# Two residual convolutions with group norms: tiles of TensorE, precision of the first convolution and where y's squares are read

### What does this kernel compute?

```python
# layer 0
g = group_norm(x)                                  # 8 groups of 2 channels, eps 1e-5, no affine
route = softmax(g.mean(axis=(2, 3)) @ fc_w.T + fc_b)
kernels = einsum('bn,noihw->boihw', route, w_experts)
y = x + conv3x3(reflect_pad(g), kernels[b]) + bias0
# layer 1
v = group_norm(y)
scale = max(abs(v)) / 128                          # over all images
q = round(clip(v / scale, -127, 127))
out = y + conv3x3(zero_pad(q), weight_int8) * (scale * scale_weight) + bias1
```

### What was edited?

The first convolution takes float32 x as it lies, with float32 weights (rstd and the residual's identity are folded into them). A partition now holds a channel of one row of a pair of rows; four such pairs share the height. Each chunk takes 96 float32 matmuls of 32 rows x 32 columns of weights over 512 pixels, in two halves, `tops` and `bottoms`, of 48; TensorE waits for all of a half before the next. The second convolution takes 144 such bfloat16 matmuls for each chunk, in four phases of 36, with a wait for all matmuls of a phase before the next. `high`, `low`, the padding operations of GpSimd and the split of weights are gone. x is held in a ring of 20 chunks, so that four chunks of the next image can be loaded and measured before the image ends. The sum of y is worked out from sums of x; ScalarE takes one copy and one square of 2048 columns, both from PSUM, in place of two of 1024 each. All 256 chunks go to `mid`; the first image is read back in the first stage's last image.

```diff
-        xs = sb("xs", [P, KC, CW], f32)
-        hl = sb("hl", [P, 2, RING * SLOTS, WP], f16)
+        xs = sb("xs", [P, SLOTS, G * WP])          # SLOTS = KC + 4, WP = W + 2, G = 4, T = 32
-                def inner(u, h, opens, done):
-                    for t in range(2):
-                        for i, (w_, part) in enumerate(((w16, 0), (w16, 1), (w16low, 0))):
-                            for odd in range(2):
...
-                def outer(u, h, opens):
...
+                def tops(k, odd):
+                    for dx in range(3):
+                        for a in range(G):
+                            for r in range(G):
+                                if k == 0 and a == 0 and r == 0:
+                                    rows = ends_x[:, odd, 0, :]
+                                else:
+                                    rows = rows_of(k, odd)[quadrant(r), a, :]
+                                at = (k % 2 * G + r) * W
+                                made = nc.tensor.matmul(acc[quadrant((a + r) % G), at:at + W], w32[quadrant(r), odd, dx * T:(dx + 1) * T],
+                                                        rows[:, dx:dx + W], start=(dx == 0), stop=False)
+                                if dx == 2:
+                                    made.then_inc(tops_done, 1)
+                def bottoms(k, odd):                # the same over the rows below, into bank (r - 1) % G
...
+                                if dx == 2:
+                                    made.then_inc(conv_done, 1)
...
+                        pe.wait_ge(square_done, n + (AHEAD - 1))
+                        settled()
+                        tops(k, odd)
+                        if k == 0 or (k >= KC - 2 and left > 0):
+                            pe.wait_ge(square_done, n + AHEAD)
+                        if k == 0:
+                            centres(b)
+                        if k == KC - 2 and left > 0:
+                            group_means(b + 1)
+                        if k == KC - 1 and left > 0:
+                            mean_sums(b + 1, 1 - odd)
+                        pe.wait_ge(tops_done, 16 * n + 16)
+                        settled()
+                        bottoms(k, odd)
...
+                    act.wait_ge(conv_done, 16 * n + 16)
+                    nc.scalar.activation(y[:, k % 2, :], acc[:, k % 2 * CW:(k % 2 + 1) * CW], ACT.Identity,
+                                         bias=y_bias[:, odd:odd + 1]).then_inc(y_done, 1)
+                    act.wait_ge(range_done, n + (AHEAD - 1))
+                    nc.scalar.activation(squared[:, k % 2, :], acc[:, k % 2 * CW:(k % 2 + 1) * CW], ACT.Square, bias=square_bias[:, bass.ds(b, 1)],
+                                         accum_out=squares[:, bass.ds(n, 1)]).then_inc(square_done, 1)
...
+                    for phase in range(G):
+                        if phase > 0:
+                            pe.wait_ge(phase_done, 12 * G * n + 12 * phase)
+                            settled()
+                        for dx in range(3):
+                            for r in range(G):
+                                bank = (r + phase) % G
+                                far = (r + 2) % G
+                                cell(r, bank, phase, dx, r, bank, u, dx == 2)
...
```

More of the change, by code:

```diff
@@ L10 @@
 P = 128
-R = P // C
-Q = 4
-KC = H // (R * Q)
+T = 32
+G = 4
+KC = H // (2 * G * G)
 N = B * KC
-CW = Q * W
+CW = G * W
+WP = W + 2
+SPARE = 4
+SLOTS = KC + SPARE
 RING = 4
[L17 to L21, removed]
 LEAD = 4
@@ L25, with conv_preact_pair @@
 ROUND = 1.5 * 2 ** 23
+AHEAD = 4
 AHEAD1 = 7
 EPS = 1e-5
-WARM = 40
-WCOLS = 6 * P
+TAPS = 6 * T
+TAPS1 = 9 * T
 PER_PART = KC * CW
+HALF = CW // 2
+ENTRIES = KC * G
+EARLY = 12 * G
+CORNER = LEAD * G
 SETUP_LINKS = 3
[L32 to L38, removed]
+IMAGE_LINKS = 24
+def conv_preact_pair(nc, x, ends, w_experts, fc, columns, w_int8, consts, out):
+    f32, bf16 = mybir.dt.float32, mybir.dt.bfloat16
     ALU = mybir.AluOpType
@@ new lines, in conv_preact_pair @@
+        cst = sb("cst", [P, 5 * P + TAPS + 3 * C])
+        avg_group, ones, ident, avg_four, repeat = (cst[:, i * P:(i + 1) * P] for i in range(5))
+        centre = cst[:, 5 * P:5 * P + TAPS]
+        place_of = cst[:, 5 * P + TAPS:].rearrange("p (k c) -> p k c", k=3)
+        fcw = sb("fcw", [P, E, C])
+        cols = sb("cols", [P, E + 7])
+        fcb, bias0, bias1, scale_w = cols[:, 0:E], cols[:, E:E + 1], cols[:, E + 1:E + 2], cols[:, E + 2:E + 3]
+        row_mask = cols[:, E + 3:E + 7].rearrange("p (t s) -> p t s", t=2)
@@ new lines, in conv_preact_pair @@
+        ones_row = sb("ones_row", [1, P])
+        minus_half = sb("minus_half", [P, C + 1])
+        half_power = sb("half_power", [P, B])
+        quarter = sb("quarter", [P, 2, 3])
+        sign = sb("sign", [P, 2])
+        bn = sb("bn", [P, 2, ENTRIES, 6])
+        diff = sb("diff", [P, 2, ENTRIES, 2])
+        st_early, st_late, st = (sb(name, [P, 2]) for name in ("st_early", "st_late", "st"))
+        spread = sb("spread", [P, 3, C])
+        gs = sb("gs", [P, 3 * (C + 1)])
+        group_mean, group_square = gs[:, 0:C + 1], gs[:, C + 1:2 * (C + 1)]
@@ new lines, in conv_preact_pair @@
+        channel_mean = gs[:, 2 * (C + 1):2 * (C + 1) + C]
+        own_mean = gs[:, C:C + 1]
+        mean_square = sb("mean_square", [P, C + 1])
+        var = sb("var", [P, C + 1])
+        rstd = sb("rstd", [P, C + 1])
+        own_rstd = rstd[:, C:C + 1]
+        off_mean = sb("off_mean", [P, C])
+        votes = sb("votes", [P, E, C])
+        ballots = sb("ballots", [P, E, C + 1])
+        logit = sb("logit", [P, E])
+        top = sb("top", [P, 1])
+        expo = sb("expo", [P, E])
+        esum = sb("esum", [P, 1])
@@ new lines, in conv_preact_pair @@
+        minus_mean = sb("minus_mean", [P, B])
+        square_bias = sb("square_bias", [P, B])
+        squares = sb("squares", [P, N])
+        maxs = sb("maxs", [P, N])
+        tot = sb("tot", [P, 2, B])
+        grp = sb("grp", [P, B])
+        root = sb("root", [P, B])
+        var1 = sb("var1", [P, B])
+        rstd1 = sb("rstd1", [P, B])
+        reach = sb("reach", [P, B])
+        q_scale = sb("q_scale", [P, B])
+        q_bias = sb("q_bias", [P, B])
+        peak = sb("peak", [P, 1])
@@ L223, in _ @@
                     sp.sem_inc(mid_out[u], 16)
-                with sp.Fori(0, KC // RING) as j:
-                    for u in range(RING):
-                        load_x(0, j * RING + u, u, j)
+                for i in range(KC):
+                    load_x(0, i, 0)
                 sp.dma_start(we[:], w_experts).then_inc(experts_in, 16)
[L229 to L233, removed]
@@ L281, in _ @@
-                image(B - 2, 1)
-                image(B - 1, 0)
-                for u in range(2):
-                    sp.wait_ge(mid_out[u], 16 * ((N - KC) // 2 + 1))
-                def step1(b, late, j, u, loads):
-                    n = b * KC + j * RING + (u + late * KC)
-                    sp.wait_ge(out_done, 2 * n + 2 + AHEAD)
-                    sp.dma_start(out[b, j * RING + u], xs[:, j * RING + u, :]).then_inc(out_sent[u], 16)
+                load_ends(0, 0)
+                load_ends(1, 1)
@@ new lines, in _, with image @@
+                for i in range(LEAD):
+                    load_x(1, i, 1)
+                def image(b, odd, left):
+                    for k in range(KC):
+                        n = b * KC + k
+                        if left > 1 or (left == 1 and k < KC - LEAD):
+                            sp.wait_ge(conv_done, 16 * n + 16)
+                            if k < KC - LEAD:
+                                load_x(b + 1, k + LEAD, 1 - odd)
+                            else:
+                                load_x(b + 2, k - (KC - LEAD), odd)
+                                if k == KC - 1:
+                                    load_ends(b + 2, odd)
+                        elif left == 0:
+                            if k < 2:
+                                sp.wait_ge(mid_out[k], 16 * (KC // 2 + 1))
+                            sp.wait_ge(conv_done, 16 * n + 16)
+                            sp.dma_start(xs[:, k, 0:CW], mid[k]).then_inc(first_in, 16)
+                        sp.wait_ge(y_done, n + (1 + AHEAD))
+                        sp.dma_start(mid[n], y[:, k % 2, :]).then_inc(mid_out[k % 2], 16)
@@ new lines, in _, with step1 @@
+                with sp.Fori(0, B // 2 - 1) as g:
+                    image(2 * g, 0, 2)
+                    image(2 * g + 1, 1, 2)
+                image(B - 2, 0, 1)
+                image(B - 1, 1, 0)
+                for u in range(2):
+                    sp.wait_ge(mid_out[u], 16 * (N // 2 + 1))
+                def step1(b, j, u, loads):
+                    n = b * KC + j * RING + u
+                    sp.wait_ge(out_done, 2 * n + (2 + AHEAD))
+                    sp.dma_start(out[b, j * RING + u], xs[:, j * RING + u, 0:CW]).then_inc(out_sent[u], 16)
@@ L410, in _, with image @@
```

(220 more changed lines are left out.)

917 lines of the change are left out of this document (267 added, 650 removed).

### What does the profiler show before the change?

How to read it: one execution, slowest core, us unless ns; L and a number is a source line. 1 busy time by engine, 2 the same in 40 slices (tenths; PEclk the granted TensorE clock), 3 DMA queues, 4 the chain that set the end, 5 groups by cost and what they waited for, 6 DMA issues and landing times.

```text
span 3606.2 us, 66157 instructions
## 1 busy us (share of the span) xinstructions
PE 3509.9 (97%) x22310; PEld 1515.7 (42%) x22310; DVE 3268.5 (91%) x3484; ACT 2189.7 (61%) x2609; POOL 638.9 (18%) x1526
## 2 busy tenths in 40 slices
PE   4999999999999999999999998999999999999999
PEld 1444444444444444444444443444444444444444
DVE  8999999999999999999999966888888888988988
ACT  2777777787787787777787784333333333333332
POOL 1233233233233233223233230000000000000000
PEclk7999999999999999999999999999999999999999
DMA  6766766666676676676676501899999999999998
GB/s 269 269 243 244 270 241 248 261 251 249 252 256 247 242 268 255 234 275 247 236 273 251 222 0 59 334 387 387 388 387 388 388 390 388 388 390 386 389 391 331
DMA packets 144874, 1043.35 MB, mean 289 GB/s; under 512 B 16464, under 2 KB 17488, under 8 KB 17744
## 3 DMA queue, kind: packets, MB, share of 16 engines
q1 hardware_dynamic: 144848, 1043.01, 76.4%
HBM read 522.33 MB, written 520.09 MB: 289 GB/s over the span
## 4 chain that ended last, share of the span: by engine, by line
PE 85%; DVE 5%; issue 4%; ACT 2%; POOL 2%; DMA 1%; DVEq 0%; ACTq 0%; POOLq 0%; SPq 0%
PE acc L699 37%; PE acc L551 31%; PE acc L567 15%; DVE w L810 1%; PE acc L704 1%; ACT hl L424 1%; ACT squared L448 1%; DMA xs<-in_x 1%; DVE maxs L901 1%; DVE bn L760 1%; POOL w L364 1%; ACT y L444 1%; DVE w16both L818 0%; DVE route L807 0%; PE acc L686 0%
## 5 line engine op out<-in xcount | busy, mean ns | idle before, releaser
L551 PE MATMUL acc<-hl,w16both 128*128 128x512 f16 x6144 | 1387.2, 380 | 12.3 <-ACT squared L448 12.3
L699 PE MATMUL acc<-hl,w 64*128 64x512 bf16 (+1 forms) x8832 | 1371.5, 377 | 0.0
L524 ACT ACTIVATE y<-xs,q_bias,q_scale 128x2048 f32 x256 | 536.5, 2096 | 845.4 <-DMA xs<-mid 751.7
L551 PEld LDWEIGHTS acc<-hl,w16both 128*128 128x128 f16 x6144 | 575.0, 97 | 794.9 <-issue 106.1
L699 PEld LDWEIGHTS acc<-hl,w 64*128 64x128 bf16 (+1 forms) x8832 | 585.8, 94 | 733.5 <-issue 194.8
L1100 DVE SCALAR_TENSOR_TENSOR xs<-acc,out_scale,xs 128x1024 f32 (+1 forms) x512 | 655.6, 1281 | 143.9 <-PE acc L699 143.9
L444 ACT ACTIVATE y<-acc,y_bias 128x1024 f32<-128x1024 f32 x480 | 533.2, 1111 | 411.8 <-PE acc L551 303.6
L901 DVE TENSOR_REDUCE maxs<-squared 128x1 f32<-128x1024 f32 x512 | 617.2, 1220 | 125.3 <-ACT squared L448 116.7
L567 PE MATMUL acc<-hl,w16both 64*128 64x512 f16 x6144 | 716.5, 377 | 13.4 <-ACT squared L448 13.4
L760 DVE BATCH_NORM_STATS2 bn<-xs 128x6 f32<-128x512 f32 (+1 forms) x1024 | 629.0, 687 | 4.0 <-DMA xs<-in_x 3.9
L894 DVE SCALAR_TENSOR_TENSOR hl<-xs,rstd,hl 128x2048 f16<-128x2048 f32 x256 | 601.6, 2350 | 13.4 <-ACT hl L424 8.1
(11 more groups left out here) (129 smaller groups left out, 750.6 us busy)
## 6 DMA issues: line engine op xcount, KB each, us to landing
xs<-in_x SPq DMA_DIRECT2D x256, 1024.0 KB, 6.3
out<-xs SPq DMA_DIRECT2D x256, 1024.0 KB, 6.8
mid<-y SPq DMA_DIRECT2D x240, 1024.0 KB, 4.5
xs<-mid SPq DMA_DIRECT2D x240, 1024.0 KB, 9.1
we<-in_w_experts SPq DMA_DIRECT2D x1, 1152.0 KB, 12.0
cst<-in_consts SPq DMA_DIRECT2D x1, 640.0 KB, 4.1
hl<-hl SPq DMA_DIRECT2D x16, 32.1 KB, 4.0
w<-in_w_int SPq DMA_DIRECT2D x1, 384.0 KB, 3.0
```

The costliest lines, as they stand in the source:

```text
L524: nc.scalar.activation(y[:, u % 2, :], xs[:, j * RING + u, :], ACT.Identity, scale=q_scale[:, bass.ds(b, 1)], bias=q_bias[:, bass.ds(b, 1) ...
L551: last = nc.tensor.matmul(acc[:, bank * W:(bank + 1) * W], w_[:, (2 * odd + t) * P:(2 * odd + t + 1) * P], hl[:, part, first:first + 2, t: ...
L699: return nc.tensor.matmul(acc[:, bank * W:(bank + 1) * W], w8[rows, weights * P:(weights + 1) * P], q16[rows, slots[0]:slots[1] + 1:step, ...
```

### What were the times without the change?

| what | before |
|---|---|
| device time, median of 3 (lowest to highest) | 3608.26 us (3606.49 to 3608.66) |
| profiled execution: its time, its span | 3608.01 us, 3606.2 us |
| busy: TensorE, VectorE, ScalarE, GpSimd | 3509.9, 3268.5, 2189.7, 638.9 us |
| chain that ended last | TensorE 85%, VectorE 5%, issue 4% |
| moved by DMA | 1043.35 MB, mean 289 GB/s |

### Faster or slower?

New time over old: 1.214, so slower.

The kernel became slower: 4382.48 us median (4353.23 to 4407.21, 4 runs) against 3608.13 us, a ratio of 1.214 with a 95% interval of 1.206 to 1.223, or 774 us more. The profiled execution took 4353.23 us, its span is 4351.4 us.

What follows compares the result with a forecast made beforehand. TensorE was to bound the first stage at 6.0 us a chunk, the transfers the second at 5.4; 70 start + 1620 + 50 between stages + 1390 = 3130 us, range 2990 to 3330.

Steps and rivals of the forecast that it cites:

- the rounds of a few warm-up matmuls: Both stages' pricing: 16 float32 matmuls in two rounds of eight tiles, 1.9 us; 32 bfloat16 in two of sixteen, 0.7 us.
- The second stage stays at the transfers' 5.4 us a chunk.: Second stage: same 240 loads and 256 stores set the pace, 1390 us; TensorE needs only 4.4 us a chunk.
- 1.1 said: Second stage, one phase: 36 matmuls over twelve tiles, three rounds of 0.23 us, with a wait perhaps 1.1 us.
- Six rounds of 0.9 us, 6.0 us a chunk: First stage: 96 float32 matmuls on 16 tiles side by side, 5.4 us, plus about 0.6 us for emptying TensorE.
- that fear: First stage: only eight float32 tiles run at once, round 1.9 us, chunk 11.4, time about 4430; slower overall 0.08.
- the 80 us of image borders: First stage: some 5 us at each of 16 borders, TensorE waiting for the previous chunk's square and new weights.
- the emptying of TensorE: First stage: about 0.6 us a chunk for emptying TensorE between the two halves.
- VectorE and the transfers come close behind.: First stage, per chunk: VectorE's statistics and maxima 5.2 us, transfers of 2.1 MB 5.4 us, close to TensorE's 6.0.

### Why was the prediction wrong?

**The main cause of the slowdown is TensorE waiting for its own instructions.** The change takes 96 small float32 matmuls a chunk in the first stage, of two records each, and 144 bfloat16 ones in the second, where the kernel before had 48 and 37, and each record of a matmul has a weight load beside it. TensorE's programs of both stages are then too long to be kept from image to image: 657 blocks of 16 KB were fetched during the run, 15 before. With both programs turned into loops, so that 170 blocks are fetched, with as many matmuls and with 2 MB more of transfers, the kernel took 3494.96 us: 887 us less than the change, more than its whole loss of 774 us. (In that kernel the first convolution reads two fixed chunks, and the second takes a neighbouring image's rows at image borders.) With the second convolution's inner loop unrolled and nothing else changed, the time rose instead, to 4510.84 us with 721 blocks. I had priced the matmuls by the rounds of a few warm-up matmuls and by their waits, and had no term for the instructions themselves. Against the forecast the first stage's matmuls took 2249 us for 1620, the second's 2008 for 1390.

**"The second stage stays at the transfers' 5.4 us a chunk."** This failed, and here lies the larger part of the slowdown: 2008 us from its first to its last matmul, not 1390 (before 1382). The phases themselves were put somewhat too low: a phase where nothing is fetched takes 1.33 us, 0.86 of matmuls and 0.47 of waiting, against 1.1 said. Four make 5.3 us a chunk, still within the transfers' 5.4. But 253 blocks were fetched in this stage, and with the program of the second convolution as one short loop, 13 blocks, it took 1381 us at 392 GB/s, the transfers' limit. So a block costs 2.6 us there, in two shares that the trace shows side by side: a pause within a phase (3.40 us in the one shown), and phases of 1.50 us in place of 0.86 after it, at the lower level of the clock (the granted clock of the stage was 0.74, and 0.99 without the fetches). The two traces divide the cost: without the 240 blocks TensorE's idle time on "issue" is 407 us shorter, 1.7 us a block, and its busy time 304 us shorter, 1.3 us a block, about what the granted clocks make of the same matmuls (892 x 0.99 / 0.74 = 1193 us, measured 1196). Its other waits grew by some 88 us, as the stage came to the transfers' limit.

**"Six rounds of 0.9 us, 6.0 us a chunk" in the first stage.** The side-by-side tiles held, the size did not. A round of sixteen float32 tiles took 1.13 to 1.26 us where eight at a time were feared to need 1.9, so that fear (a chunk of 11.4 us, and a time of 4430 us) did not come true; that the measured 4382 us lie near its time is a coincidence. (The 4430 us also left out the 80 us of image borders and the emptying of TensorE that the forecast counted.) But in the looped chunks, with almost no fetch, a chunk takes 7.0 us, where I took the 0.9 us of a round from rounds on fewer tiles; that is 256 us over 256 chunks. TensorE stood idle for 0.15 us between the halves where 0.6 us were assumed; what running empty costs within the rounds was not separated. What stretches the round was not tried. The image borders, 5 us each or 80 us said, are the rest of that kernel's first stage: 2003 - 256 x 7.0 = some 210 us, with 157 blocks fetched in the chunks that stay unrolled. On top come the fetches: with 245 blocks fewer the first stage took 2008 us for 2249, 1.0 us a block. A block costs less here than in the second stage. Two things differ in the trace: TensorE's idle time on "issue" before these matmuls is 203 us for 402 blocks, 0.5 us a block, against 415 us for 253, 1.6 us; and the granted clock stayed at 0.98 to 1.00 in the first stage's windows and fell to 0.73 in the second's. Why the pauses are shorter here was not tested.

**"VectorE and the transfers come close behind."** Their costs were right (2.28 us and 4 x 0.68 us for VectorE's two operations) but they were not reached; VectorE stood idle 698 us waiting for ScalarE's squares, which come after its copies, and these waited 1164 us for TensorE.

**What the two trace rows hid.** The rows that the rounds were priced from showed a few warm-up matmuls, 16 float32 ones in 1.9 us and 32 bfloat16 ones in 0.7: the pace of one burst. The kernel before fetched hardly any program again, as its 15 packets show, so no row of a busy time could warn of it; the count of instructions in the change's own loops could.

The Trainium skill, "Runtime: NRT & Kernel Launch", section "Instruction fetch mechanics", says that an engine's instruction memory is refilled in blocks of 16 KiB, 256 instructions, that TensorE's holds 2048 of them, and that crossing a block is mostly hidden. The block size agrees (657 packets, 10.76 MB). The size of the memory fits, and the runs only bracket it: a loop of 4 chunks, 1152 matmuls and weight loads, fetched nothing in the second pass shown, and a body of 12 chunks, 3456 of them, was fetched for every image. That it is mostly hidden does not agree: a block cost 2.6 us in the second stage and 1.0 us in the first.

### What carries over to other kernels?

Before many small tiles replace a few large matmuls, count TensorE's instructions in the loop that repeats, weight loads included, and compare the pace that the tiles should reach with what one block of instructions costs; a body that is longer than what stays in the engine (here 1152 of these instructions stayed and 3456 did not) pays for its blocks in every pass. In a profile this looks like "issue" at the top of the chain, a fallen clock, no busy engine, and megabytes on the instruction queue. Here short loops were worth 887 us, and the kernel with them, which reads fixed chunks, took 113 us less than the one before the change.

### What did the runs show of the hardware that was not expected?

- A block of 16 KB took about 1 us in flight (3009.29 to 3010.27 us in the pause shown), but TensorE stood for 3.40 us, and started 1.36 us after the block had landed.
- In 38.3 us of the second stage with five fetches the granted clock was 0.67, in the next 21.6 us with none and as many matmuls 0.95, though TensorE had to wait between phases in both.
- With the second convolution's loop unrolled, 64 blocks more cost 2.5 us each; with it as one short loop, 240 blocks fewer gave 2.6 us each (one execution of either, set against the fastest of the change).
- In the first stage, where the granted clock hardly fell (0.98 to 1.00), a block cost 1.0 us.
